# Token maximum of the ffn rows: per-block PE transposes and bank maxima instead of one maximum over the blocks

### Which function is being tuned?

```python
def act_quant(x):
    scale = 127.0 / jnp.clip(jnp.max(jnp.abs(x), axis=-1, keepdims=True), 1e-05)
    return jnp.clip(jnp.round(x * scale), -128, 127) / scale
...
h = bit_linear(x, w1)                 # 256 -> 1024
h = depthwise_conv1d(h.transpose(0, 2, 1), conv_w, conv_b)   # 3 taps along the tokens
h = jax.nn.silu(h.transpose(0, 2, 1))
return bit_linear(h, w2)              # act_quant(h): maximum over 1024 channels of each token
```

### What was edited?

The maximum over blocks (`colmax`) and its merge go. Each silu block is transposed by PE into a bank (`ht.m`, four transposes of 128 x 128), two blocks behind the product, and DVE takes from this bank the absolute maximum over the block's 128 channels for each token, into `rowmax`. A small last maximum goes over the eight blocks. All `ht` take bank 1; the products `g.m` take turns in banks 2, 3 and 0, where they had all four. The merge tables of all four engines are new.

```diff
 TURNS = {
-    0: [..., "x3.0", "g.2", "g.6", "f.0", ...]
+    0: [..., "x3.0", "g.2", "g.5", "f.0", ...]
-    1: [..., "x3.1", "g.3", "g.7", "f.1", ...]
+    1: [..., "x3.1"] + [f"ht.{m}" for m in range(8)] + ["f.1", ...]
-    2: [..., "g.0", "g.4", "amax", "x4.0", ...]
+    2: [..., "g.0", "g.3", "g.6", "scale", "x4.0", ...]
-    3: [..., "g.1", "g.5", "scale", "x4.1", ...]
+    3: [..., "g.1", "g.4", "g.7", "x4.1", ...]
 }
 MERGE = {...}            # new orders for pe, act, dve, pool
+        rowmax = [sb(f"rowmax{s}", [P, KM, NT]) for s in range(SLOTS)]
 # PE
-                for m in range(KM):
+                for m in range(KM + 2):
...                          # the product g.m, as before, where m < KM
-                p = take("amax")
-                side.wait("colmax", 1)
-                for t in range(NT):
-                    last = pe.transpose(p[:, t * P:(t + 1) * P], colmax[s][:, 0, t * P:(t + 1) * P], ident)
-                fill("amax", last)
-                yield
+                    if m >= 2:
+                        p = take(f"ht.{m - 2}")
+                        side.wait("hid", m - 1)
+                        for t in range(NT):
+                            last = pe.transpose(p[:, t * P:(t + 1) * P], hid[s][:, m - 2, t * P:(t + 1) * P], ident)
+                        fill(f"ht.{m - 2}", last)
+                        yield
 # DVE
-                for m in range(KM):
+                for m in range(KM + 2):
...                          # the two outer taps of g.m, as before, where m < KM
-                    if m % 4 == 3:
-                        side.wait("hid", m + 1)
-                        n = st(vec.tensor_reduce(colmax[s][:, m // 4, :],
-                                                 hid[s][:, m - 3:m + 1, :].rearrange("p m t -> p t m"),
-                                                 AX, ALU.max, apply_absolute_value=True))
-                        yield
+                    if m >= 2:
+                        p = side.full(f"ht.{m - 2}")
+                        read_by(s, f"ht.{m - 2}", vec.tensor_reduce(rowmax[s][:, m - 2, :],
+                                                                    p[:].rearrange("p (t h) -> p t h", t=NT),
+                                                                    AX, ALU.max, apply_absolute_value=True))
+                        yield
+                side.read(f"ht.{KM - 1}")
+                n = st(vec.tensor_reduce(amax2[s][:, 0, :], rowmax[s][:].rearrange("p m t -> p t m"), AX, ALU.max))
                 wt(n)
-                done(vec.tensor_tensor(colmax[s][:, 0, :], colmax[s][:, 0, :], colmax[s][:, 1, :], ALU.max),
-                     "colmax", s)
-                yield
-                p = side.full("amax")
-                read_by(s, "amax", vec.tensor_reduce(amax2[s][:, 0, :], p[:].rearrange("p (t h) -> p t h", t=NT),
-                                                     AX, ALU.max))
-                side.read("amax")
                 done(scales(amax2[s]), "scale", s)
```

More of the change, by code:

```diff
@@ L39 @@
 TURNS = {
-    0: ["x1.0", "u.2", "y.0", "x2.0", "x3.0", "g.2", "g.6", "f.0", "a.0", "a.2", "j.0"]
+    0: ["x1.0", "u.2", "y.0", "x2.0", "x3.0", "g.2", "g.5", "f.0", "a.0", "a.2", "j.0"]
     + [f"pT.{i}" for i in range(8)] + ["k.0", "m.0"],
-    1: ["x1.1", "u.3", "y.1", "x2.1", "x3.1", "g.3", "g.7", "f.1", "t.0", "t.2", "j.1"]
+    1: ["x1.1", "u.3", "y.1", "x2.1", "x3.1"] + [f"ht.{m}" for m in range(8)] + ["f.1", "t.0", "t.2", "j.1"]
     + [f"pv.{t}" for t in range(4)] + ["k.1", "m.1"],
-    2: ["u.0", "v.0", "o.0", "e.0", "g.0", "g.4", "amax", "x4.0", "a.1", "a.3", "x5.0", "q.0"]
+    2: ["u.0", "v.0", "o.0", "e.0", "g.0", "g.3", "g.6", "scale", "x4.0", "a.1", "a.3", "x5.0", "q.0"]
     + [f"s.{i}" for i in range(0, 8, 2)] + ["oT.0", "x6.0"],
-    3: ["u.1", "v.1", "o.1", "e.1", "g.1", "g.5", "scale", "x4.1", "t.1", "t.3", "x5.1", "q.1"]
+    3: ["u.1", "v.1", "o.1", "e.1", "g.1", "g.4", "g.7", "x4.1", "t.1", "t.3", "x5.1", "q.1"]
     + [f"s.{i}" for i in range(1, 8, 2)] + ["oT.1", "x6.1"],
@@ L88 @@
     "hid": KM,
-    "colmax": 1,
     "scale": 1,
@@ L102 @@
     "pe":
[L103 to L106, removed]
+        "010001111010101000110011111111110100011110110010001011100001100000001101100000100011111100110000"
@@ L107 @@
+        "011000110101010110100010101111011000000101011110110011001100011001001101010010111110000111001001"
+        "110110110111000001111110000110000110100001111011001000110101010010111000000111011011000110000110"
+        "110101100110100000111111110000010010111111101101110001011110100110011111100010111110011111011111"
+        "1010010111",
     "act":
-        "010001010000011011110100000001100011011110010010000110001001101111101111111111011000001110110100"
-        "010000000000000000100110011100101100010011001110110111001110010110101001000011001010001100111100"
@@ L110 @@
-        "011001001011001100110000110001110111010010110101101111111100011000111111011100100100010110101000"
-        "00100000000010010011111110001110111111001011111010111111101110110001101111101111110001111",
+        "000101011000100011111000101000011110101010100110000000000001110111111111011110100001000001110001"
+        "010011001000010000000010111011101011111110010110010111101110010110100000110001001001100011010011"
+        "110000011000111010001001011011100011111010001001001111111111010001110001101010001011010100110100"
@@ L112 @@
+        "00010000000101111101001111111110111111110101100111100101101101111101011010011011010010111",
     "dve":
[L113 to L116, removed]
@@ L117 @@
-        "001100110111001000000110111111111100101011111111011100000100110110101001111111100110111000000101"
-        "1111001000001000101011111101101101111110110111010000011100110100",
+        "000100000111110001111000011011101110010001110001101000100110101111000001010010000101101100010001"
+        "101000000000010011101010101000011011110101111101001001000101011101100111111111001111011011001101"
+        "011100011111011101000111001100111100111111100011001101000010010010000010001010000000000000000110"
@@ L119 @@
+        "000111110100110000001110100111101101010000000001101110100100100111111110111001000101101101100011"
+        "101011111111111101100101011011110000101111111111111000001111110001111110111111100000000000000000"
+        "0000000000000000000000001111111111111111111111111111111111111111",
     "pool":
-        "000000110000100000010111011111111110111010000010000000010001110000111111111111111111000000000000"
-        "0000000000111100111111110001011101001011111001000000000000111111111111111111111100001111000111",
+        "001000011000010000100111111101100010011111000000000010000000011111111111111111111111000000000000"
@@ L122 @@
+        "0000010010100100111111111011100011111100010100000000000000111111111111111111111100001111000111",
 }
@@ L702, in batch @@
-                p = take("amax")
-                side.wait("colmax", 1)
-                for t in range(NT):
-                    last = pe.transpose(p[:, t * P:(t + 1) * P], colmax[s][:, 0, t * P:(t + 1) * P], ident)
-                fill("amax", last)
-                yield
+                for m in range(KM + 2):
+                    if m < KM:
+                        p = take(f"g.{m}")
+                        for cols in [half(0), half(1)] if m == 0 else [slice(0, S)]:
+                            for part, buf in enumerate((xhi[s], xlo[s])):
+                                if m == 0 and part == 0:
+                                    side.wait("xhi", cols.stop // (2 * P))
+                                if m == 0 and part == 1:
+                                    side.read(f"x3.{cols.start // (2 * P)}")
+                                for k in range(KD):
+                                    last = pe.matmul(p[:, cols], w1q[:, k, m * P:(m + 1) * P], buf[:, k, cols],
+                                                     start=part + k == 0, stop=part + k == 2)
+                        fill(f"g.{m}", last)
+                        yield
[6 more added lines that the diff above has]
+                        yield
@@ L1410, in batch @@
-                wt(n)
-                done(vec.tensor_tensor(colmax[s][:, 0, :], colmax[s][:, 0, :], colmax[s][:, 1, :], ALU.max),
-                     "colmax", s)
-                yield
-                p = side.full("amax")
-                read_by(s, "amax", vec.tensor_reduce(amax2[s][:, 0, :], p[:].rearrange("p (t h) -> p t h", t=NT),
-                                                     AX, ALU.max))
-                side.read("amax")
+                for m in range(KM + 2):
+                    if m < KM:
+                        g = side.psum(f"g.{m}")
+                        c = gconv[s][:, m % 4, :]
+                        side.wait("gmid", m + 1)
+                        n = st(vec.scalar_tensor_tensor(c[:, 1:S], g[:, 0:S - 1], fcs[:, m, 0:1], c[:, 1:S],
+                                                        ALU.mult, ALU.add))
```

(8 more changed lines are left out.)

### Where does the old version spend its time?

How to read it: one execution, slowest core, us unless ns; L and a number is a source line. 1 busy time by engine, 2 the same in 40 slices (tenths; PEclk the granted TensorE clock), 3 DMA queues, 4 the chain that set the end, 5 groups by cost and what they waited for, 6 DMA issues and landing times.

```text
span 480.0 us, 5912 instructions
## 1 busy us (share of the span) xinstructions
PE 399.5 (83%) x2048; PEld 311.5 (65%) x2048; DVE 346.2 (72%) x590; ACT 251.5 (52%) x510; POOL 182.6 (38%) x211
## 2 busy tenths in 40 slices
PE   3558997955968789999999998588797789999994
PEld 3436886743746576787777776366585656886683
DVE  2499969898999986472478468998599896654530
ACT  4322437344354347477852688502766535765647
POOL 4601446125353843253150342434734414730103
PEclk9969999877789789999999999795899899999998
DMA  5994100010000000000100001000000000000002
GB/s 144 253 261 126 45 0 1 2 44 1 1 0 0 1 0 1 1 2 0 43 2 1 0 2 44 0 2 1 1 0 0 0 3 1 0 1 0 1 0 89
DMA packets 17372, 12.90 MB, mean 27 GB/s; under 512 B 6759, under 2 KB 16320, under 8 KB 17344
## 3 DMA queue, kind: packets, MB, share of 16 engines
q1 hardware_dynamic: 16880, 12.32, 8.4%
q10 hardware_dynamic: 144, 0.20, 0.8%
q0 software_dynamic: 320, 0.02, 0.0%
HBM read 10.23 MB, written 2.10 MB: 26 GB/s over the span
## 4 chain that ended last, share of the span: by engine, by line
PE 46%; DVE 34%; ACT 9%; issue 4%; DMA 2%; POOL 2%; SPq 1%; POOLq 0%; ACTq 0%; DVEq 0%
PE bank L640 7%; PE bank L605 7%; PE bank L621 6%; PE bank L767 4%; PE bank L749 4%; PE bank L587 4%; DVE arena L1429 3%; PE bank L671 3%; DVE arena L1432 3%; DVE pad L1397 3%; DVE colmax L1406 3%; DVE arena L1458 3%; DVE arena L1353 3%; PE bank L738 2%; DVE pad L1401 2%
## 5 line engine op out<-in xcount | busy, mean ns | idle before, releaser
L1023 POOL TENSOR_TENSOR rstd<-vareps,halfneg 128x2 f32<-128x2 f32 x48 | 33.7, 703 | 159.5 <-ACT xn L847 78.4
L1471 DVE TENSOR_REDUCE smax<-bank 128x8 f32<-128x512 f32 x32 | 22.0, 687 | 37.0 <-PE bank L749 36.7
L621 PE MATMUL bank<-W_out_sb,arena 128*128 128x256 f32 x128 | 35.3, 432 | 6.9 <-ACT arena L960 6.9
L621 PEld LDWEIGHTS bank<-W_out_sb,arena 128*128 128x128 f32 x128 | 26.9, 217 | 13.2 <-ACT arena L960 6.9
L749 PE MATMUL bank<-kbd,arena 128*128 128x512 f32 x64 | 34.4, 619 | 0.1
L1458 DVE SCALAR_TENSOR_TENSOR arena<-pad,acs,arena 128x512 f32<-128x512 f32 x32 | 30.4, 953 | 5.6 <-POOL arena L1106 5.3
L587 PE MATMUL bank<-eye_sb,xn 128*128 128x128 f32 x128 | 22.0, 302 | 12.9 <-POOL xn L1031 9.7
L767 PEld LDWEIGHTS bank<-vbd,arena 128*128 128x128 f32 x256 | 31.3, 192 | 1.6 <-DVE arena L1485 1.2
L767 PE MATMUL bank<-vbd,arena 128*128 128x34 f32 x256 | 31.6, 270 | 0.5 <-DVE arena L1485 0.3
L1406 DVE TENSOR_REDUCE colmax<-arena 128x512 f32<-128x2048 f32 x8 | 30.1, 3766 | 2.4 <-ACT arena L937 2.2
L932 ACT ACTIVATE pad<-bank,fc,fcs 128x512 f32<-128x512 f32 x32 | 24.6, 771 | 12.5 <-PE bank L697 12.3
(11 more groups left out here) (206 smaller groups left out, 1082.6 us busy)
## 6 DMA issues: line engine op xcount, KB each, us to landing
xin<-in_x_dram SPq DMA_DIRECT2D x4, 512.0 KB, 3.8
arena<-in_L_ffn_w_dram SPq DMA_DIRECT2D x2, 1024.0 KB, 7.4
out_dram<-arena SPq DMA_DIRECT2D x8, 256.0 KB, 2.2
pad<-in_L_attn_W_in_dram SPq DMA_DIRECT2D x2, 512.0 KB, 8.1
arena<-in_L_attn_w_in_dram SPq DMA_DIRECT2D x2, 256.0 KB, 4.5
arena<-in_L_xattn_W_dram SPq DMA_DIRECT2D x1, 512.0 KB, 3.9
W_out_sb<-in_L_attn_W_out_dram SPq DMA_DIRECT2D x1, 512.0 KB, 5.7
arena<-in_dft_dram SPq DMA_DIRECT2D x2, 256.0 KB, 5.4
```

The costliest lines, as they stand in the source:

```text
L621: last = pe.matmul(p[tt // 2][:, tt % 2 * D:(tt % 2 + 1) * D], lhs[:, k, tt * P:(tt + 1) * P], weights[:, k, :], start=row is None and k = ...
L1023: done(pool.tensor_tensor(rstd[s][:, 2 * h:2 * h + 2], vareps[s][:, 2 * h:2 * h + 2], halfneg[:, 0:2], ALU.pow), "rstd", s)
```

### How fast was the old version?

| | us |
|---|---|
| median of 3 runs (lowest, highest) | 482.64 (481.3, 486.24) |
| the profiled execution | 481.83, span 480.0 |
| PE busy | 399.5 (83%) |
| DVE busy | 346.2 (72%) |
| ACT busy | 251.5 (52%) |
| POOL busy | 182.6 (38%) |
| chain that ended last, by engine | PE 46%, DVE 34%, ACT 9% |

### Did it help?

The edit cost 1.3% of the run time.

The changed kernel takes 488.88 us (median of 4 runs, 487.19 to 490.62) against 482.79 us before (482.64 above, with one run fewer). The ratio is 1.013, with a 95% interval from 1.010 to 1.0161: about 6 us slower. The profiled execution took 489.18 us, its span 487.3 us.

The account below looks back on a forecast made before the run. It took DVE to set the pace around the change: about 13 us less DVE work, about half gained, some 6.5 us of 482.6, with 31 us of PE time paid, gave 476 us, range 467 to 487.

Parts of the forecast that it names:

- DVE sets the pace in the ffn: In three of four ffn stretches DVE is busy 93% to almost 100%; PE has 3.9 to 4.7 us slack in about 20.
- not half: Over the whole kernel, about half of DVE's 13 us was counted as gained, some 6.5 us of 482.6.
- The sum of DVE's work: Per batch, 7.5 us of maxima and 0.69 us of merge go, 4.8 and 0.2 us come; 13 us less in all.
- 31 us of new PE time: 28 more PE transposes for each batch at about 0.27 us, 7.6 us a batch, 31 us in all.
- time in which PE waited for DVE: Between 80 and 152 us and from 360 us on, most new PE time goes there; from 340 to 360 it doesn't fit.
- strongest way to the other side: In the ffn PE becomes the limit, its transposes waiting in order: about 491 us; slower by over 1% had chance 0.18.
- 491 us: Whole-kernel time if half of PE's 31 us shows and only 6.5 us of DVE is won back.
- The shorter tail: Behind the last silu, 3.77 us of maximum and 0.69 us of merge go; transposes start at once, one block left.

### Why was the prediction wrong?

The main cause of the 6 us is the new work itself. With the transposes and bank maxima of seven of the eight blocks left out, and all else as changed, the kernel took 482.0 us, against 488.9 us with them and 482.3 us for the kernel before. What the change took off DVE did not pay for it. In round figures: lighter old maxima alone gave 4 us, the new step tables with their three banks for the products took about as much back, and the new work came on top with 6 to 7 us.

The prediction argued that DVE sets the pace in the ffn, since it was busy for 93% to almost 100% in three stretches. This step failed. With the old maxima cut from four blocks to one and nothing added, DVE had 23.1 us less to do and the kernel took 478.8 us instead of 482.3 us: about a sixth came through (2.4 to 5.7 us by the interval), not half. The rest turned into idle time of DVE. A DVE that is full is not the same as one that is waited for: the slots' steps stand in a fixed order on every engine, and the lighter DVE waited for longer, before one of its steps 8.5 instead of 2.2 us for PE, before another 8.7 instead of 5.2 us for ACT. The Trainium skill (Perfetto Trace Analysis, section Identifying the Most-Contended Engine) says that the engine with the highest occupancy is to be optimised first, and judges TensorE by its weight loads and not by its matmuls. Here DVE was busier than the weight loads in all four stretches (16.82 against 15.36 us where it was closest), and relieving it by 23.1 us brought about 4 us.

The sum of DVE's work was right. It forecast 13 us less from the maxima. The rows give 30.1 us, 2.7 us for the merges and 2.8 us for the four old bank maxima away, and 21.9 us and 0.8 us added: 12.9 us less. (The whole of DVE fell by 19.9 us, the rest in other groups.)

It counted 31 us of new PE time, 112 transposes at 0.27 us each, and held that most of it would go into time in which PE waited for DVE. This step failed too, in size and in kind. Four transposes overlap: in the changed kernel four took 0.60 us at a granted clock of 1.00 and 1.11 us at 0.50, and all 128 kept PE busy for 20.3 us, so the 112 new ones for some 18 us. They did not fill idle time either: PE's idle time rose by 4.0 us. PE's busy time rose by only 3.3 us (399.5 to 402.8) because the rest of its work took some 14 us less, while the mean granted clock rose from 0.926 to 0.956. And the kernel did not take the transposes for nothing. With the maxima of seven blocks left out and all transposes kept, it took 488.0 us; with three quarters of those transposes left out as well, 484.2 us, though the intervals of these two just touch.

It named as the strongest way to the other side that PE's transposes wait in order for silu blocks and for the single bank; its 491 us came close. The direction was right, the mechanism only in part. With the silu wait taken away the kernel still took 489.7 us. With every wait and hand-over kept, but the transposes and the maxima of seven blocks cut to a quarter, it took 483.5 us; with the transposes cut likewise and the maxima whole, 488.9 us. So waiting for silu is not the cause and handing over the bank costs little by itself, but the length of the maxima costs 5.5 us. Shorter maxima also free the bank sooner (PE's weight loads waited 9.3 instead of 14.7 us for them), and two banks were not tried, so what the single bank adds stays open.

Cutting the transposes alone left 488.9 us and leaving out the maxima alone 488.0 us; only both together brought 484.2 us. It is not shown that each half hides the other. The granted clock fell with each cut alone, from 0.956 or 0.957 in three of the changed kernel's four runs to 0.948 and less, and the time may have gone with the clock: with the transposes cut, four runs took from 485.8 us at 0.948 to 492.5 us at 0.939.

The shorter tail was forecast rightly and did not help: in the second slot's first ffn the time from the last silu to the scales fell from 8.1 to 3.0 us, but the time from the first product to the end of the last silu rose from 25.6 to 36.5 us.

The prediction left the new step tables out of the sum. They, with the bank turns, are why the relief does not show at all: in the new tables, with only one block of eight in the maximum and 35.3 us less on DVE than before, the kernel is no faster than before (ratio 0.9981, 0.9954 to 1.0007), while the lighter maxima in the old tables gave 0.9916. Some of that may lie in the bank turns of the products, three instead of four, which that run keeps; they were not tried apart. The tables delay the first ffn product by 9.0 us, but that ffn makes up for nearly all of it (its scales start 0.9 us later than before). With the old order up to that product it came only 1.6 us earlier, and the time was 487.6 us, so how much of the loss lies in the head stays open. It is the second slot's first ffn that got longer, from 33.7 to 39.4 us up to the scales, and with the work of seven blocks left out it still took 37.1 us, so more than half of that comes with the tables and bank turns. That the tables are bad for this work is not shown: in the old order, its new steps placed by hand, it took 499.8 us.

### What carries over to other kernels?

Where several engines run in a fixed order of steps, a full engine is not yet the one that is waited for: before moving work off it, make its instructions shorter without adding anything, and see how much of it the end gives back. Where new work on two engines forms a chain, cut its halves together too: cut one at a time, each half may look free. And compare the granted clock of the runs before a cut that changes nothing is read as work that costs nothing. Instructions that run into one another are counted by the time of a group, not by the sum of their lengths.

### What did the runs show of the hardware?

The old maximum over four blocks reads 2048 elements of each partition and took 3.77 us. A sum over 2048 neighbouring elements on the same engine took 2.28 us:

```profile
30.00 2.28 DVE L1185 TENSOR_REDUCE wsum<-arena 128x1 f32<-128x2048 f32 x1
```

The two differ in that the old maximum steps from block to block, 512 elements apart, writes 512 results, and takes a maximum and not a sum; which of these costs the 1.5 us was not tried. The Trainium skill (VectorE: DVE Perf Modes, section The perf-mode tier table) lists reductions at the same rate throughout, from SBUF or a bank. For the two over 2048 elements the traces do not agree, for 512 elements they do: 128x512 took 0.682 us from SBUF in the run with the lighter maxima and 0.684 us from a bank in the changed kernel.

PE's busy time did not follow its work. With 84 transposes left out, PE was busy for 400.7 us against 402.8 us, at a granted clock of 0.940 against 0.956. But the clock does not simply go by the number of matmuls. With all transposes kept and the maxima of seven blocks left out, it was 0.934 and PE was busy for 409.4 us; with 2048 matmuls each, it was 0.926 in the kernel before and 0.939 with the lighter maxima. What sets the mean clock of a kernel stays open.

Within one trace a full PE and a full clock go together: in the kernel before, from 200 to 220 us, PE was busy all the time at a granted clock of 1.00, and from 320 to 340 us for 13.54 of 20 us at 0.74. The Trainium skill (TensorE: Matmul & The Clock Gate, Part 1) says that the clock follows how busy PE has been; these two stretches agree with it.
